# Spare rows of the attention operands: four GpSimd memsets replaced by transfers from a small on-chip block

**Profiler page.** The page is one execution under the profiler, slowest core; times in us unless marked ns, Lnnn a source line. Parts: engine busy times, 40 slices in busy tenths (PEclk is TensorE's granted clock), DMA queues, the critical chain, the costliest instruction groups (busy, mean ns, idle before and its releaser), DMA issues. The chain is left out here.

```text
span 1104.3 us, 17294 instructions
## 1 busy us (share of the span) xinstructions
PE 934.2 (85%) x5816; PEld 614.2 (56%) x5816; DVE 711.8 (64%) x1254; ACT 488.4 (44%) x634; POOL 165.1 (15%) x102
## 2 busy tenths in 40 slices
PE   0778999999889187899999988948988975998895
PEld 0544545454479163455545457937975454897445
DVE  5798888881184769888878028355575286557438
ACT  1313555557822031455555863123344653334554
POOL 8130010130040603001032004024001100000300
PEclk9998999999999699899999999969998997999898
DMA  4354031200010145404020004082001001000000
GB/s 120 50 98 121 1 57 23 40 2 2 1 39 2 40 67 87 116 1 73 7 40 1 2 1 39 1 192 53 1 1 39 1 21 58 1 1 1 1 1 39
DMA packets 28315, 39.83 MB, mean 36 GB/s; under 512 B 14912, under 2 KB 20928, under 8 KB 27456
## 3 DMA queue, kind: packets, MB, share of 16 engines
q1 hardware_dynamic: 27072, 35.49, 15.2%
q0 software_dynamic: 1152, 3.15, 1.8%
HBM read 17.38 MB, written 4.19 MB: 20 GB/s over the span
## 5 line engine op out<-in xcount | busy, mean ns | idle before, releaser
L393 ACT ACTIVATE p_sb<-ps 128x1024 f32<-128x1024 f32 x256 | 248.5, 1022 | 201.0 <-PE ps L668 201.0
L490 DVE TENSOR_REDUCE mx<-ps 128x1 f32<-128x512 f32 x384 | 262.2, 690 | 54.3 <-PE ps L642 53.3
L642 PE MATMUL ps<-k_stack,q_stack 128*128 128x512 f32 x512 | 218.0, 452 | 30.4 <-DVE mq L496 17.6
L642 PEld LDWEIGHTS ps<-k_stack,q_stack 128*128 128x128 f32 x512 | 92.3, 190 | 137.7 <-DVE mx L490 53.3
L668 PE MATMUL ps<-q_stack,k_stack 128*128 128x512 f32 x512 | 164.6, 410 | 0.0
L682 PE MATMUL ps<-p_sb,v_sb 128*32 128x256 f32 x2048 | 155.3, 389 | 0.8 <-ACT p_sb L393 0.8
L668 PEld LDWEIGHTS ps<-q_stack,k_stack 128*128 128x128 f32 x512 | 91.8, 190 | 36.4 <-ACT p_sb L393 18.0
L682 PEld LDWEIGHTS ps<-p_sb,v_sb 128*32 128x32 f32 x2048 | 44.4, 108 | 73.4 <-issue 62.4
L496 DVE TENSOR_REDUCE mq<-ps 128x1 f32<-128x1024 f32 x64 | 72.6, 1211 | 1.8 <-PE ps L642 1.8
L585 PE MATMUL ps<-ident,xn 128*128 128x128 f32 x96 | 20.8, 374 | 60.3 <-DVE xn L459 60.3
L519 DVE RECIPROCAL rs<-ps 128x16 f32<-128x16 f32 x16 | 4.1, 258 | 88.9 <-PE ps L690 88.9
(11 more groups left out here) (259 smaller groups left out, 1824.8 us busy)
## 6 DMA issues: line engine op xcount, KB each, us to landing
q_stack<-qk_hi SPq DMA_DIRECT2D x64, 64.0 KB, 2.3
k_stack<-qk_hi SPq DMA_DIRECT2D x64, 64.0 KB, 2.4
k_stack<-qk_lo SPq DMA_DIRECT2D x64, 64.0 KB, 2.4
q_stack<-qk_lo SPq DMA_DIRECT2D x64, 64.0 KB, 2.3
w_raw<-in_L_ffn_w_dram SPq DMA_DIRECT2D x4, 1024.0 KB, 6.5
h_mid<-h SPq DMA_DIRECT2D x2, 1024.0 KB, 4.5
h_next<-h_mid SPq DMA_DIRECT2D x2, 1024.0 KB, 4.9
u_h<-h_mid SPq DMA_DIRECT2D x2, 1024.0 KB, 5.7
```

Source lines behind the costliest of these rows:

```text
L393: act.activation(p_sb[:, n % 2, 2 * jp:2 * jp + 2, :], ps[:, 2 + 2 * jp:4 + 2 * jp, :], ACT.Exp, scale=SCALE).then_inc(p_set, 1)
L490: dve.tensor_reduce(mx[:, g % 2, n:n + 1], ps[:, u % (RING if u < AHEAD else 2), :], AX.X, ALU.max).then_inc(s_max, 1)
L642: pe.matmul(ps[:, u % ring, :], q_stack[0:KR, slot, t * P:(t + 1) * P], k_stack[0:KR, slot, kh * BANK:(kh + 1) * BANK], start=True, stop=T ...
```

**Timings so far.**

| What | Before |
|---|---|
| Median of three runs | 1105.69 us (1105.46 to 1108.58) |
| The profiled execution: its span | 1104.3 us |
| TensorE, VectorE, ScalarE, GpSimd busy | 934.2, 711.8, 488.4, 165.1 us |
| Spare rows of one batch on GpSimd | 3.51 + 3.51 us (slots 0 to 3), 5.21 + 5.21 us (slots 4 to 9) |
| Memset of 128x2048 f32 at the start (`v_sb`) | 1.80 us |
| Transfer of 64 KB into a slot, from issue to landing | 2.3 us (median), 64 in each of four kinds |
| Bytes moved by the whole kernel | 39.83 MB |

**Reference program.**

```python
h = tok_W[x]                                   # (2, 1024, 256)
# layer 0: 16 heads of 16 columns
n = layernorm(h)
q, k, v = split(n @ qkv_w + qkv_b)
h = h + softmax(q @ k.T / 4) @ v @ proj_w + proj_b
h = h + relu(layernorm(h) @ w1 + b1) @ w2 + b2
# layer 1: one head of width 256 on scaled rows, then a mixture of experts
h = h + attention1(layernorm(h))
h = h + experts1(layernorm(h))
```

**Patch.** A block `fill` of 128 rows by 2 x 1024 values is set by two GpSimd memsets per batch, one half to zeros and one to ones. SyncE then issues four transfers that copy rows 64 to 127 of it into the spare rows, repeating the 1024 values over the slots: 64 rows x 4 slots x 4 KB for each stack, and then 64 rows x 6 slots x 4 KB for each. They stand in SyncE's program ahead of the transfers into the slots, and the first product of a head waits for them instead of for the memsets.

```diff
+        fill = at("fill", [P, 2, N], F32, p_at + 16 * KC * D)
...
+                sp.wait_ge(fill_set, b * 2 + 2)
+                for s0, s1 in ((0, GH), (GH, SLOTS)):
+                    for stack, which in ((q_stack, 0), (k_stack, 1)):
+                        sp.dma_start(stack[NEG:KR, s0:s1, :].bitcast(F32),
+                                     fill[NEG:KR, which:which + 1, :].broadcast_to([KR - NEG, s1 - s0, N])).then_inc(fill_in, 16)
...
-                for n, (s0, s1) in enumerate(((0, GH), (GH, SLOTS))):
-                    pool.sem_inc(past, 1)
-                    pool.memset(q_stack[NEG:KR, s0:s1, :].bitcast(I32), 0).then_inc(rows_set, 1)
-                    pool.wait_ge(rows_set, b * 6 + 2 * n + 1)
-                    pool.sem_inc(past, 1)
-                    pool.memset(k_stack[NEG:KR, s0:s1, :].bitcast(F32), 1.0).then_inc(rows_set, 1)
-                    pool.wait_ge(rows_set, b * 6 + 2 * n + 2)
+                pool.sem_inc(past, 1)
+                pool.memset(fill[:, 0, :], 0.0).then_inc(fill_set, 1)
+                pool.memset(fill[:, 1, :], 1.0).then_inc(fill_set, 1)
...
-                        pe.wait_ge(rows_set, b * 6 + (2 if hd < GH else 4 if hd < SLOTS else 5 if hd < SLOTS + GH else 6))
+                        if hd < SLOTS:
+                            pe.wait_ge(fill_in, b * 64 + (32 if hd < GH else 64))
+                        else:
+                            pe.wait_ge(rows_set, b * 2 + (1 if hd < SLOTS + GH else 2))
```

More of the change, by code:

```diff
@@ L156, in first_layer @@
         rows_set = sem("rows_set")
+        fill_set = sem("fill_set")
+        fill_in = sem("fill_in")
         slot_in = [sem(f"slot_in{s}") for s in range(SLOTS)]
@@ L319, in _ @@
                 pool.memset(q_stack[NEG:NEG + 2, 0:GH, :].bitcast(F32), 0.0).then_inc(rows_set, 1)
-                pool.wait_ge(rows_set, b * 6 + 5)
+                pool.wait_ge(rows_set, b * 2 + 1)
                 pool.wait_ge(st_mm, b * G * 2 * STEPS + 4 * STEPS)
@@ L328, in _ @@
                     pool.wait_ge(slot_in[s], b * uses * HIW + uses * HIW)
-                pool.wait_ge(rows_set, b * 6 + 6)
+                pool.wait_ge(rows_set, b * 2 + 2)
                 pool.sem_inc(past, 1)
```

**After the run.** Run time went up by 0.8%.

The changed kernel takes 1114.94 us (median of four runs, 1113.76 to 1117.01) against 1106.06 us for the kernel before in the same comparison. The ratio is 1.008, with a 95% interval of 1.0064 to 1.0096: 0.8% slower. The profiled execution has a span of 1112.6 us.

What follows compares the result with a forecast made beforehand. The prediction took VectorE's normalisation, blocked by memsets, to pace each batch's start: 26 us to regain, but copies at 220 GB/s delaying slot 0 leave scores 2 and 4 us earlier, 6 us in sum. It gave 1099 us, between 1081 and 1110.

Steps and rivals of the forecast that it cites:

- The memsets hold up the normalisation, worth 26 us: At each batch's start, spare-row memsets block VectorE's normalisation; lifting this gives back 11.5 and 14.5 us, if nothing else holds scores.
- the two memsets that are left: Before normalisation in each batch: the change's two remaining memsets take together about 1.8 us and are over when it begins.
- The copies stand in the way of slot 0: At each batch's start, 5.24 MB of copies go ahead of the slots' transfers in the same queue, delaying the scores.
- The forecast's 4 us from the end of the copies to the first scores: First batch: slot 0's eight transfers queue behind copies ending at 44 us and add some 4 us; scores start at 48.
- 220 GB/s for the copies, 24 us: Spare-row copies at each batch's start: estimated rate nearer the transfers between partitions, so 24 us per batch.
- 164 GB/s from the slots' small transfers: Lower bound on the copies' rate: transfers between partitions ran at 105 GB/s with engines 0.64 busy; copies would take 32 us.
- 383 GB/s from a store and gathers: Upper bound on the copies' rate, from transfers before batch two at 138 GB/s, 0.36 busy: copies take 14 us, time 1080 us.
- the forecast's own sum: Both batches' starts: scores at 48 instead of 50 us and 400 instead of 404, together 6 us gained.
- the forecast's counter-case: At 164 GB/s slots wait for 32 us copies; scores start 6 and 4 us later, time 1116 us; slower had chance 0.20.

**Why the prediction was wrong.**

The main cause of the slower time: each batch moves 5.24 MB of copies through the transfer engines just ahead of the eight transfers that fill slot 0, the first of ten slots that each hold one head's operands. At 179 GB/s the copies run until 50.6 us in the first batch, and the first scores wait for slot 0 until 53.83 us, 3.9 us later than before, although VectorE had all that they need ready at 38.43 us. In the second batch the start slips by 10.1 us in all (404.12 to 414.26 us), and the kernel takes 1114.94 us instead of 1106.06 us. With the same bytes split around the transfers of slots 0 to 3 the first scores started at 38.63 us and the kernel took 1098.67 us; with half the bytes copied, and the other half set by late memsets, 40.57 us and 1089.18 us. With the same bytes issued by GpSimd into its own queue, 52.24 us and 1113.87 us.

- **The memsets hold up the normalisation, worth 26 us: right.** Eight tiles took 14.76 and 17.72 us beside the memsets of the spare rows and 2.67 and 3.60 us without. With the memsets put behind the normalisation, and no copies, the kernel took 1079.9 us, 26.3 us less. In the trace of before, tiles end with the memsets:

```profile
18.25 3.51 POOL L300 MEMSET k_stack<- 64x4096 f32 x1 [0.15 <-POOL q_stack L297]
...
21.91 5.21 POOL L297 MEMSET q_stack<- 64x6144 int32 x1 [0.15 <-POOL k_stack L300]
...
21.96 0.47 PE L585 MATMUL ps<-ident,xn 128*128 128x128 f32 x1 [21.96 <-DVE xn L459]
...
27.33 0.47 PE L585 MATMUL ps<-ident,xn 128*128 128x128 f32 x1 [4.89 <-DVE xn L459]
```

TensorE takes up the next tile at 21.96 and 27.33 us, just after memsets that started at 18.25 and 21.91 us and lasted 3.51 and 5.21 us. The Trainium skill, "SBUF — State Buffer", section "Who interferes with whom", says that a VectorE instruction in a two-port mode, which `tensor_scalar` can enter, and a GpSimd instruction block each other fully on a shared port pair; the times agree with that, though no run shows which mode VectorE was in. One detail was off: the two memsets that are left were to be over when normalisation begins. In the second batch they started at 375.95 and 376.85 us, the normalisation at 376.61 us, and one of its tiles took 1.34 us.

- **The copies stand in the way of slot 0: right in kind.** The first scores do wait for the last transfer into slot 0, 16.91 and 19.14 us. The forecast's 4 us from the end of the copies to the first scores are 3.2 us in the first batch. The reason given, that the slots' transfers queue behind the copies in one queue, was not the cause: with the copies in GpSimd's queue the kernel took 1113.87 us, and SyncE's issues still needed about 2.8 us each. It is the bytes under way ahead of slot 0 that count, in either queue.
- **220 GB/s for the copies, 24 us: the step that failed.** It was an estimate between two bounds, 164 GB/s from the slots' small transfers and 383 GB/s from a store and gathers. The copies ran at 177 to 179 GB/s with the engines 0.96 to 0.97 busy, close to the lower bound, and 5.24 MB at 179 GB/s are 29.3 us instead of 23.8. The forecast had the copies end at 44 us and the scores start at 48; the copies ended at 50.6 us and the scores started at 53.83. So the rate accounts for 5.5 of the 5.8 us by which the first batch missed, and it turned a start 2 us earlier than before into one 3.9 us later.
- **What the sum left out.** With 179 GB/s put into it, the forecast's own sum has the scores 3.3 and 1.4 us late and a time of about 1110 us, an estimate. The measured time is over 4 us longer still. That it came so close to the forecast's counter-case, 1116 us at 164 GB/s with a chance of 0.20 for slower, is in part luck. One part of the rest is TensorE's clock, for which the sum had no term: the engine idles from 36.9 us, and the granted clock is 0.50 from 40 to 60 us, where it was 1.00 before; while it is low the lag behind the kernel before grows from 3.9 to 6.3 us, of which 5.5 stay. The way from the first scores to the first transposed ones, the second products of the same operands, grew from 44.8 us (50.0 to 94.8) to 46.4 us (53.8 to 100.2) in the first batch. In the second batch the way from the start of the normalisation to the first scores grew by 3.6 us (34.09 to 37.65), of which the sum at 179 GB/s has 1.4. The rate was not all: with the copies read from rows 0 to 63 they ran at 208 to 212 GB/s and the first scores started at 49.5 us, earlier than before, and still that one run took 1108.99 us beside 1106.19 us before.
- **How much of it lasts.** Of the 11.1 us that the kernel is behind at the end of the second batch's scores, 8.3 us remain at the end of the span. In the two profiled executions the lag falls by about 1.5 us at each of two places where TensorE's granted clock was low before and not after: 0.56 from 658.5 to 661.5 us and 0.50 from 955 to 957.5 us before, 1.00 in the same products after (669.2 to 671.2 and 964.6 to 966.2 us). Nothing in the change aims at that.

Still open are what limits the copies to 179 GB/s, and how copies of GpSimd's queue hold up an issue of SyncE for 2.8 us; only that they do was measured.

**What to carry to other kernels.**

Work taken from a fast engine is not free because another unit is idle: multiply its bytes out, and look at what that unit is needed for next. Where a rate has to be guessed, take it from the transfers most like the new ones: here the copies between rows of on-chip memory ran at 177 to 179 GB/s, close to the 164 worked out from the slots' transfers, which also stay on the chip, and far from the 383 of a store and gathers. Where the sign of the forecast hangs on that rate, as it did here, say so in the chances, and give a wait that leaves TensorE idle a term for the slower clock behind it. When the trouble is that two engines block each other, moving the work in time may be enough: one wait, with the memsets left as they were, gave 26 us.

**What the runs showed of the hardware that was not expected.**

- A second queue gave the small transfers no way past the large ones: SyncE's issues of 0.59 us became 2.5 to 3.4 us while copies of GpSimd's queue were in flight.
- Copies from rows 64 to 127 to the same rows ran at 177 to 179 GB/s, copies from rows 0 to 63 to rows 64 to 127 at 208 to 212 GB/s in one run. Copies of half as many rows, 64 to 95, ran at 174 to 179 GB/s.
- Score products of 96 rows instead of 128, with the same columns, went with a granted clock of 0.50 from 70 to 100 us; at 128 rows with the same copies it was 1.00 and 0.74 from 70 to 90 us, and the kernel 7 us faster (1089.18 beside 1096.27 us).
